# Another order of the second MLP's products, and of the work that feeds them, on four engines

## The edit

On PE the five units 10 to 14 of each pass change their order. They had an order of their own (P1, P5, D5, P6, D3, P2, D1, P7, D6, P4, D7, D2, P3, D4); now they take the one that unit 15 had and keeps: P1, D5, P5, D3, P6, D1, P2, D6, P7, D7, D2, P4, D4, P3. The number of matmuls is the same. On ACT some of the splits trade places. On DVE most of a unit's list is in a new order: `make_z12` of u-1 goes to the head of the next unit, the low parts of P2's weights, of H00 and of the sum P7, and `hidden_sum` P4, come before `fast_add` P5, `make_z22` comes after the low part of D3's weights, and in unit 15 an adapter part comes ahead of `make_z22`. No instruction is added or dropped.

```diff
--- before.py
+++ after.py
@@ -894,20 +894,7 @@
                 for h in QUADS:
                     block_products(p, 0, h, 0, True)
                 for u in range(1, UNITS):
-                    if fast(u - 1) and fast(u):
-                        terms(p, u, P1, P5)
-                        fast_down(p, u - 1, P5)
-                        terms(p, u, P6)
-                        fast_down(p, u - 1, P3)
-                        terms(p, u, P2)
-                        fast_down(p, u - 1, P1)
-                        terms(p, u, P7)
-                        fast_down(p, u - 1, P6)
-                        terms(p, u, P4)
-                        fast_down(p, u - 1, P7, P2)
-                        terms(p, u, P3)
-                        fast_down(p, u - 1, P4)
-                    elif fast(u - 1):
+                    if fast(u - 1):
                         terms(p, u, P1)
                         fast_down(p, u - 1, P5)
                         terms(p, u, P5)
@@ -1312,29 +1299,28 @@
                     hidden(p, layer, u - 1, H01)
                     copy_p1(p, u)
                     split_sum(p, u - 1, P4)
+                    weight_part(p, u, P7)
                     split_part(p, u - 1, P2)
-                    weight_part(p, u, P7)
                 copy_p5(p, u)
+                weight_part(p, u, P4)
                 if then:
                     split_part(p, u - 1, P4)
-                weight_part(p, u, P4)
                 copy_u2(p, u)
                 weight_part(p, u, P3)
                 if then:
                     copy_down(p, u - 1)
                 hidden(p, layer, u, H00)
                 if fast(u):
-                    split_part(p, u, P5)
+                    split_part(p, u, P5, P3)
                     weight_part(p, u + 1, P1)
                     hidden(p, layer, u, H11)
-                    split_part(p, u, P3)
                     weight_part(p, u + 1, P5)
                     split_part(p, u, P1, P6)
                     hidden(p, layer, u, H10)
+                    weight_part(p, u + 1, P6)
                     split_sum(p, u, P5)
-                    weight_part(p, u + 1, P6)
+                    split_part(p, u, P7)
                     split_sum(p, u, P7, P6)
-                    split_part(p, u, P7)
                 else:
                     adapter_part(p, 0)
                     hidden(p, layer, u, H11)
@@ -1771,58 +1757,52 @@
 
                 then = fast(u - 1)
                 if then:
+                    make_z12(p, u - 1)
+                    weight_part(p, u, P2)
+                    hidden(p, u - 1, H00)
+                    low_sum(p, u - 1, P7)
+                    hidden_sum(p, u - 1, P4)
                     fast_add(p, u - 1, P5)
-                    weight_part(p, u, P2)
-                    hidden_sum(p, u - 1, P4)
-                    low_part(p, u - 1, P7, P2)
-                    low_sum(p, u - 1, P7)
-                    fast_add(p, u - 1, P3)
-                    low_part(p, u - 1, P4)
+                    low_sum(p, u - 1, P6)
                     weight_part(p, u, P7)
                     hidden(p, u - 1, H01)
-                    low_sum(p, u - 1, P6)
-                    weight_part(p, u, P4)
-                    weight_part(p, u, P3)
+                    low_part(p, u - 1, P2)
                     low_sum(p, u - 1, P4)
+                    fast_add(p, u - 1, P3)
+                weight_part(p, u, P4)
+                if then:
+                    low_part(p, u - 1, P4)
+                weight_part(p, u, P3)
+                if then:
+                    fast_add(p, u - 1, P6)
                 else:
-                    weight_part(p, u, P4)
-                    weight_part(p, u, P3)
                     add(p, layer, u - 1, 0, *range(KC))
                 if fast(u):
+                    low_part(p, u, P5, P3)
+                    make_z22(p, u)
+                    weight_part(p, u + 1, P1)
                     if then:
-                        make_z22(p, u)
-                        fast_add(p, u - 1, P6)
-                        low_part(p, u, P5)
-                        weight_part(p, u + 1, P1)
-                        low_part(p, u, P3)
                         fast_add(p, u - 1, P7)
+                        fast_add(p, u - 1, P2)
                     else:
-                        low_part(p, u, P5)
-                        make_z22(p, u)
-                        weight_part(p, u + 1, P1)
-                        low_part(p, u, P3)
                         add(p, layer, u - 1, 1, *range(KC))
                     weight_part(p, u + 1, P5)
-                    if then:
-                        fast_add(p, u - 1, P2)
                     low_part(p, u, P1, P6)
                     hidden_sum(p, u, P5)
                     hidden_sum(p, u, P6)
                     hidden_sum(p, u, P7)
+                    weight_part(p, u + 1, P6)
                     low_sum(p, u, P5)
-                    make_z12(p, u)
+                    hidden(p, u, H11)
                     if then:
                         fast_add(p, u - 1, P4)
-                    weight_part(p, u + 1, P6)
+                    add_x(p, layer, u)
+                    low_part(p, u, P7)
+                else:
                     hidden(p, u, H00)
-                    hidden(p, u, H11)
-                    add_x(p, layer, u)
-                else:
-                    fast_add(p, u - 1, P6)
-                    hidden(p, u, H00)
+                    adapter_part(p, 0)
                     make_z22(p, u)
                     fast_add(p, u - 1, P7)
-                    adapter_part(p, 0)
                     fast_add(p, u - 1, P2)
                     adapter_part(p, 1)
                     hidden(p, u, H11)
```

## What the kernel has to compute

```python
attn_out = jnp.einsum('btT,bTd->btd', attn, v) @ Wp + bp
cms_out = gelu(attn_out @ cW1 + cb1) @ cW2 + cb2 + target_embed
concat = jnp.concatenate([attn_out, cms_out], axis=-1)        # 1024 features
modifier = gelu(concat @ mW1 + mb1) @ mW2 + mb2               # 1024 -> 2048 -> 512
out = jnp.clip(x + cms_out + modifier, 0.0, 1.0)
```

## Baseline

| | us |
|---|---|
| median of three runs | 2072.68 |
| the profiled execution, its own time | 2071.84 |
| its span | 2069.9 |
| PE busy in the span | 2049.0 (99%) |
| DVE busy | 1544.7 (75%) |
| ACT busy | 1012.2 (49%) |
| POOL busy | 362.7 (18%) |

### Profiler output for the unedited kernel

How to read it: one execution, slowest core, us unless ns; L and a number is a source line. 1 busy time by engine, 2 the same in 40 slices (tenths; PEclk the granted TensorE clock), 3 DMA queues, 4 the chain that set the end, 5 groups by cost and what they waited for, 6 DMA issues and landing times.

```text
span 2069.9 us, 27672 instructions
## 1 busy us (share of the span) xinstructions
PE 2049.0 (99%) x9500; PEld 1692.2 (82%) x9500; DVE 1544.7 (75%) x2353; ACT 1012.2 (49%) x1844; POOL 362.7 (18%) x378
## 2 busy tenths in 40 slices
PE   9999999999999999999999999999999999999998
PEld 7888888887788888888788888888778888888876
DVE  6576677888767666888877666788876766768987
ACT  5464454555356444555435544555534645445552
POOL 0011112321101102233000110233200111032211
PEclk9999999999999999999999999999999999999999
DMA  7411211212321121112461112022242011111143
GB/s 283 167 31 41 72 46 62 72 63 106 143 82 41 51 77 46 46 62 72 177 206 31 45 58 76 26 72 72 105 161 92 15 58 52 67 62 56 52 143 92
DMA packets 42376, 169.77 MB, mean 82 GB/s; under 512 B 5624, under 2 KB 9720, under 8 KB 34808
## 3 DMA queue, kind: packets, MB, share of 16 engines
q1 hardware_dynamic: 42096, 167.97, 23.4%
q10 hardware_dynamic: 144, 0.03, 0.0%
HBM read 146.97 MB, written 21.01 MB: 81 GB/s over the span
## 4 chain that ended last, share of the span: by engine, by line
PE 90%; DVE 6%; issue 2%; ACT 1%; DMA 1%; SPq 0%; DVEq 0%; ACTq 0%
PE psum L664 80%; PE psum L1002 2%; PE psum L965 2%; PE psum L761 1%; PE psum L739 1%; DVE acc L1666 1%; DVE wdp L1421 1%; PE psum L1005 1%; DVE wsm L1421 1%; PE psum L978 1%; DVE acc L1690 0%; DVE fpart L1421 0%; DVE zt L1652 0%; DVE acc L1687 0%; PE psum L990 0%
## 5 line engine op out<-in xcount | busy, mean ns | idle before, releaser
L664 PE MATMUL psum<-hs,wd 128*128 128x512 f32 x1920 | 448.2, 390 | 0.5
L664 PEld LDWEIGHTS psum<-hs,wd 128*128 128x128 f32 x1920 | 360.2, 188 | 76.7 <-DVE acc L1690 2.2
L664 PE MATMUL psum<-cop,wsm 128*128 128x512 f32 x1416 | 354.8, 390 | 0.0
L664 PE MATMUL psum<-aop,wsm 128*128 128x512 f32 x1320 | 333.6, 390 | 2.6 <-ACT psum L1211 2.6
L664 PE MATMUL psum<-aop,wsc 128*128 128x512 f32 x1320 | 311.4, 390 | 0.0
L664 PEld LDWEIGHTS psum<-cop,wsm 128*128 128x128 f32 x1416 | 265.9, 188 | 55.1
L664 PEld LDWEIGHTS psum<-aop,wsm 128*128 128x128 f32 x1320 | 247.6, 188 | 55.4 <-issue 4.1
L664 PEld LDWEIGHTS psum<-aop,wsc 128*128 128x128 f32 x1320 | 247.6, 188 | 51.2
L1690 DVE TENSOR_TENSOR acc<-psum,acc 128x512 f32<-128x512 f32 x256 | 167.6, 685 | 84.3 <-PE psum L664 84.1
L1421 DVE TENSOR_TENSOR hs<-hs_raw,hs 128x512 fp32r<-128x512 f32 x256 | 179.0, 707 | 43.5 <-ACT hs_raw L1242 43.4
L1666 DVE TENSOR_TENSOR acc<-psum,acc 128x1024 f32<-128x1024 f32 x144 | 175.3, 1218 | 35.9 <-PE psum L664 35.6
(11 more groups left out here) (191 smaller groups left out, 3049.6 us busy)
## 6 DMA issues: line engine op xcount, KB each, us to landing
w1m<-m_in SPq DMA_DIRECT2D x32, 1024.0 KB, 4.9
w1c<-c_in SPq DMA_DIRECT2D x32, 512.0 KB, 3.5
w<-c_in SPq DMA_DIRECT2D x32, 512.0 KB, 3.6
w<-m_in SPq DMA_DIRECT2D x32, 512.0 KB, 3.5
gains<-roles_in SPq DMA_DIRECT2D x30, 512.0 KB, 4.6
fw<-fused SPq DMA_DIRECT2D x6, 2048.0 KB, 10.2
fused<-fw SPq DMA_DIRECT2D x4, 2048.0 KB, 7.6
xmid<-x SPq DMA_DIRECT2D x4, 2048.0 KB, 6.9
```

Source lines behind the costliest of these rows:

```text
L664: mm = nc.tensor.matmul(out, lhs(a), rhs(b), start=(start and n == 0), stop=(stop and n == total - 1), skip_group_check=reopened)
```

## On the chip

Slower: a run takes 3.3% more time than it did.

The changed kernel takes 2140.68 us, the median of four runs (2136.36 to 2142.93), against 2072.53 for the kernel before in the same comparison: ratio 1.0326, 95% interval 1.0308 to 1.0344, 68 us slower. Its profiled execution took 2135.29 us, with a span of 2133.4: 63.5 more than the span before. The prediction added 60. The profiled execution is the quickest of the five: its mean granted clock is 0.994, that of the other four 0.991 to 0.993.

What follows compares the result with a forecast made beforehand. PE bound the old kernel; in the new one DVE's 16.9 + 1.3 + 0.3 + 1.5 + 0.9 + 1.1 = 22.0 us exceeds PE's 19.04. Net 15.1 a pass, 60 in all, gives 2133 us, range 2092 to 2160.

Steps and rivals of the forecast that it cites:

- DVE's list: From D6's end to the next unit's D3, DVE's 25 instructions take 16.9 us, under PE's 19.04.
- The round trip: DVE stands 1.3 us for D3's weights, which need POOL's L628 and then an ACT split.
- The w2 sums: Three POOL sums behind the w2 transfer reach a little past D5's turn on DVE: 0.3 us.
- L606 and L608: These POOL sums hold DVE's low parts of D3's and P1's weights: 1.5 us a unit.
- L610: This POOL sum, starting behind P5's weights, holds DVE's sum P6: 0.9 us a unit.
- L613: This POOL sum, behind P2's weights, holds DVE ahead of fast_add P5: 1.1 us a unit.
- Steady units: Units 11 to 15: D3 3.0 us late in each, 3.1 with the slow restart.
- Unit 10, 2.5: In the first unit of the new order, D3 is 2.5 us late, 2.6 with the restart.
- The adapter part in unit 15: The adapter part ahead of make_z22 on DVE is covered by D7 and D2 on PE: 0.
- The clock: Rival, chance 0.02: pauses lower PE's clock, each of 24 costing 1.5 us more, 36 in all; 2169 us.
- clean chain's second anchor: DVE's work from P4's end makes D3 0.25 late; rival, chance 0.20, adds only L613's 1.10: 2095 us.
- Full holds: Rival, chance 0.05: each of POOL's four 128x512 sums holds DVE 1.29 us, 1.7 more a unit; 2174 us.

Runs made afterwards that it cites:

- Experiment 5: Changed kernel with the low part and ACT split of D3's weights moved back behind make_z22 and P1's weights: 2152.64 us.
- Experiment 6: Changed kernel with only POOL's sum L613 in the second MLP written as a memset: 2108.69 us.
- experiments 1: Kernel before with only the new order on PE; the lists of DVE and ACT stay old: 2122.02 us.
- experiment 2: Changed kernel with the old order on PE, so only the lists of ACT and DVE are new: 2263.45 us.
- experiment 3: Changed kernel with POOL's four 128x512 sums per unit of the second MLP written as memsets: 2080.75 us.
- 8: Kernel before, unit 15 in the fast PE order, make_z22 ahead of fast_add P6 there, unit 9's D5 and D3 weight splits together on ACT and DVE: 2070.67 us.
- 9: Kernel before with unit 15's PE order and unit 9's splits changed, and unit 15's second-MLP work ahead of the adapter's on DVE: 2064.81 us.
- experiment 4: Changed kernel with eight extra, never read matmuls on PE ahead of D3 in units 11 to 15: 2129.55 us.

## Review

### Why the prediction came out as it did

The sign, the gate and the total were right (2133 said, 2140.68 measured), but the total by some luck, since two errors partly cancel: delays of PE counted some 8 us too high, and at least 11 us of clock left out. By its steps:

- **PE's side**: held. The old waits are gone, and a group still takes 1.36.
- **DVE's list, 16.9 us** from D6's end to D3: 0.4 short. The D3 at 431.24 comes 21.35 us after D6's end (409.89). Of these 1.37 are the round trip and 0.51 + 1.10 + 1.10 holds, which leaves 17.3 for the 25 instructions.
- **The round trip, 1.3**: right, 1.30 of idle time in front of the second `wdp<-comb`. Experiment 5 shows that it can't be taken away by itself.
- **The w2 sums, 0.3**: not there; L625 ended (410.91) before DVE came to D5's low part (411.31).
- **L606 and L608, 1.5**: the term that was most over-sized. In this unit only one instruction was held, 0.51. In other units the second `wdp<-comb` was held as well, by 0.63, for which a row of the second pass stands, with L606 beside it:

```profile
962.61 1.05 DVE L1407 TENSOR_TENSOR wdp<-comb,wdp 128x256 fp32r<-128x256 f32 x1 [1.30 <-ACT wdp L1180]
```

```profile
962.08 1.30 POOL L606 TENSOR_TENSOR comb<-w1m 128x512 f32<-128x512 f32 x1
```

  With both, 1.1 of the 1.5, the wait is 2.8 (2.76 there). Which it is hangs on when the w1 transfer lands: in the unit shown above L606 waited 0.69 for it and started at 413.23, behind the second `wdp<-comb`; here it started at 962.08, without a wait. The step took both holds from the earlier trace rows without moving them.
- **L610, 0.9**: 1.10, and on D6's low part, not on `hidden_sum` P6.
- **L613, 1.1**: 1.10, and ahead of `fast_add` P5 as said. Experiment 6 gives 1.0 of it back.
- **Steady units**: 3.0 late each said. The printed waits are 2.55 on average ((55.9 - 4 * 1.24) / 20), 2.1 to 3.1 singly, and so the delays 2.71: 6 us less over 20 units.
- **Unit 10, 2.5**: a printed wait of 1.24, a delay of 1.40, another 4 us less. L613 did not hold DVE there. DVE and POOL of the changed kernel:

```profile
335.03 0.68 DVE L1407 TENSOR_TENSOR hs<-hs_raw,hs 128x512 fp32r<-128x512 f32 x1
...
336.23 0.68 DVE L1638 TENSOR_TENSOR t_raw<-hs_raw,zt 128x512 f32<-128x512 f32 x1
336.83 1.22 DVE L1652 TENSOR_TENSOR acc<-psum,acc 128x1024 f32<-128x1024 f32 x1
```

```profile
335.19 2.86 POOL L613 TENSOR_TENSOR w1m<-w1m,comb 128x512 f32<-128x512 f32 x1 [6.30 <-DVE wsm L1407]
```

  Here POOL stood behind three DVE instructions and got through beside the `fast_add`, though it started as far into the instruction before as at 427.13, where it won. Which of the two gives way can't be read from the starts; this stays open.
- **The adapter part in unit 15, 0**: wrong. It isn't covered when its own ACT split is late, here because ACT stood 3.12 us for the transfer of the adapter weight (`raw_d`). Three of four passes lose 2.1 us together at P4:

```profile
507.33 1.23 DVE L1407 TENSOR_TENSOR wdn<-raw_d,wdn 128x1024 fp32r<-128x1024 f32 x1 [1.88 <-ACT wdn L1261]
```

- **The clock, given 0.02 and a price of 36**: the step that failed. It rested on one pause of 3.06 at full clock. One pause that did nothing does not clear 24 of them: 7 of 24 fell, at 1.63 each. And that one was luck. The same pause near the start (2.88 to 3.10 us) stands in all twelve kernels traced here, and in five of them, the experiments 1, 2, 3, 8 and 9, the clock fell behind it. The stretch of the earlier trace rows in experiment 3, with a granted clock of 0.89:

```profile
25.00:40.00 15.00, 11.90 (x46) 9.38 (x45) 14.65 (x23) 6.68 (x9) 0.00 (x0) 0.89 0.64 239
```

  As a rival (a fall behind each pause) it was wrong, as a term it was missing; experiment 4 gives the 11 us back. The Trainium skill (TensorE: Matmul & The Clock Gate, Why this matters for your kernels) advises against idle gaps on PE between bursts of matmuls. The rows of the changed kernel agree with it in kind, 7 of 24, where the earlier trace rows did not.
- **The rivals.** Experiment 3 has the clean chain's second anchor in force, but only with POOL's reads gone; L610 did meet DVE busy. Full holds did not occur: at most 1.1 each, never 1.29.

The delays at D3 were said to be 70 us and are 60 (55.9 + 24 * 0.16), those at P4 add 2.6, and the clock 11.4. That is 4 us more than said, against the 3.5 between 60 and 63.5. The same 0.16 stands behind what the prediction called waits too small to be printed in unit 15: D1 was due at 486.73 and came at 487.24, 0.51 late where 0.35 is printed.

The median adds to this. It stands 5.4 us above the profiled execution, where the prediction took 0.84 from the kernel before. The mean granted clock of the other four executions is 0.001 to 0.003 lower, which by an estimate is 2 to 6 us (0.001 * 2135 and 0.003 * 2135): more falls than seven would account for the 5.4. No trace of them is there to show it.

### What to carry to other kernels

An order on one engine and the in-order lists of the others are one object: the same order on PE cost 49 us with one list on DVE, 68 with another and 3 with a third, and it takes one walk from a wait to its producer to see which instruction stands wrongly in front. Count for each bank or buffer what its last reader has queued ahead of it, and put instructions that wait for a late input behind those whose input is ready. Where such a walk gives repeated pauses of 2 us or more on PE, add a term for the clock, between none and all of them, and don't take it from a single pause in a single execution.

### What the hardware showed that was not expected

- The granted clock fell to the 1.2 GHz level after pauses of 1.84 (once, in experiment 2), 2.00, 2.06, 2.16 and up to 3.03 us, and not after others of 3.06 and 3.12, nor in the first pass of the changed kernel. In experiment 5 it did fall after pauses of 3.12, and the same pause near the start cost it in five kernels of twelve. After the 29 pauses of 3.50 us and more in the experiments 2 and 5 it fell every time. Below that the pause's length alone doesn't tell it; what else does stays open.
- Eight useless matmuls in each of 20 pauses made the kernel 11 us faster.
- POOL's 128x512 sum holds a DVE instruction with both inputs in SBUF by up to 1.1; a memset of the same tile (0.53) holds none. In the other direction the sum took 2.86 when DVE went ahead, where it takes 1.29 undisturbed. The same pair at the same distance went either way.
